# Building a mixture-of-experts route table with choices innermost in 16 bits, and splitting expert weights per group

## The chip, the cores and the metric

The kernel runs on one core of one Trainium2 chip. The metric is the device time of one execution in microseconds (us), lower is better. The engines are TensorE (PE in the profile, PEld for its weight loads), VectorE (DVE), ScalarE (ACT), GpSimd (POOL) and SyncE (SP), which issues most of the DMAs.

## The reference, cut to what matters

Six layers follow one another on x of 8 x 512 tokens with 128 features: expert layer, gated scan layer, the same expert layer again, token-shift layer, causal attention, token-shift layer. The change touches the expert layer, which occurs twice:

```
h      = layernorm(x)                      # per token, eps 1e-5
logits = h @ gate_w                        # 8 experts
top_vals, top_idx = top_k(logits, 2)
mult1, mult2 = softmax over the logits that lie within 2 % of the chosen one, taken at the chosen one
w      = sum over both choices of mult * one_hot(choice)
out    = sum_e w[t,e] * (silu(h @ w1[e]) * (h @ w3[e])) @ w2[e]      # F = 512
x      = x + 0.5 * out
```

## The kernel before, in words

Tokens lie in X as 32 tiles of 128 (partition = token in the tile). One expert layer is `route` followed by `run_experts`; the weighted rows are added to X at the start of the next layer. Each of these is a block in which every engine has its own program, and a block ends with a barrier of all engines.

`route(k)`, k = 0 for the first expert layer and 1 for the second:

- DVE takes statistics of all 32 tiles (`stats`, L168), then 22 small instructions make mean and reciprocal root (`finish`, L178 to L207), then 32 instructions write the normalised tiles XN (L300). For k = 0 it first waits for the whole of X.
- For each batch b of 4 tiles, PE transposes XN into TP (`turn`, L411), ACT copies TP to XT (L390), PE multiplies by the gate weights into LG (L421). PE's order is turn(b+1) and then the gate matmuls of b.
- DVE then picks both choices of every token (L307 to L325), PE counts how many tokens before this one took the same expert (RK, L427 and L428), and DVE turns that into a slot number for each of the 64 choices in a partition (32 tiles x 2). Each expert's slots are padded to groups of 256; there are 39 groups, so 78 tiles of slots.
- The slot to token table: DVE splits a slot into HIGH (slot tile) and LOW (row), and builds one-hot tables in bf16: TILE1 (L355, 64 choices x 78), ROW1 (L364, 64 choices x 128, in four pieces). TILEX holds TILE1 times the token's partition (L360, DVE) and TILE1 times its tile number (L450, POOL). 64 matmuls (L436), one for each choice, accumulate ROW1 transposed times TILEX in INV. DVE makes TOKEN of it (L378 to L381), and the block ends.
- For k = 0 alone, the weights w1 and w3 of all experts are split once: ACT writes the high parts (L395), then POOL the low parts (L447), one instruction for each of w1 and w3.

`run_experts`: for each of the 39 groups, POOL gathers 256 rows by TOKEN (L498), PE transposes them (L592), ACT and DVE split them into high XH and low XL (L561, L514), PE makes gate and up projections, each as high x high, low weight x high, high x low (L601, L602, L605), ACT applies silu, DVE multiplies (L521), PE projects down (L622), ACT copies out (L572), SP stores. The weights of group i+1 are copied to WC by DVE in `weights(i + 1)` (L508) before `hidden(i, 0)`; all four tables (high and low of w1 and w3) go in one instruction of 2048 elements. `low_x(i + 1)` (L514) comes after `hidden(i, 0)`. In the first 8 groups DVE also runs a piece of `token_weights` (L530 to L540) after `hidden(i, 1)`. The third matmul of a group (the first L605 of m_gp) waits for low_x.

The order on every engine is the order in which the code is written; there is no scheduler. X, the constant table CT (with iota, partition and tile numbers) and the weights arrive through one SP queue in the order X, CT, gate, w1, w3.

Of the kernel before, what the change touches and what calls it, by code (L numbers as in the profile page):

```python
# [18 lines left out]
P = 128  # L19
# [8 lines left out]
SLOT_TILES = SPANS * SPAN  # L28
EPS_LN, EPS_RMS = 1e-5, 1e-6
# [71 lines left out]
def build_macaron(nc, x, consts, gate_w, w1, w3, w2, vecs, conv_diag, in_proj, head_mix, out_proj, ffn_w, w_qkv, head_rows, w_o, masks, out):  # L101
    with ExitStack() as ctx:
# [111 lines left out]
        def experts(k):  # L214
# [4 lines left out]
            with ExitStack() as inner:  # L219
                loaded = {s: sem(f"{n}{s}_loaded") for s in ("x", "table", "gate", "w1", "w3", "w2", "rest")} if k == 0 else None  # L220
# [9 lines left out]
        def route(k, n, loaded, EID, TOKEN, AL, NUM, PR, M, exp_done):  # L230

            with ExitStack() as c:
                ln = layernorm(n + "ln", c, tiles=TILES, halves=1)
# [16 lines left out]
                HIGHB, LOWB = (sb(n + s, [P, TILES, 2], BF16, c) for s in ("HIGHB", "LOWB"))  # L250
                TILE1 = sb(n + "TILE1", [P, TILES, 2, SLOT_TILES], BF16, c)
                TILEX = sb(n + "TILEX", [P, TILES, 2, 2, SLOT_TILES], BF16, c)
                ROW1 = sb(n + "ROW1", [P, TILES, 2, P], BF16, c)
# [5 lines left out]
                (xn_ready, turned, xt_ready, logits_done, num_ready, choice_ready, ranks_done, route_link, tiles_ready,  # L259
                 rows_ready, inverse_done, xn_stored) = (sem(n + s) for s in (  # L260
                    "xn_ready", "turned", "xt_ready", "logits_done", "num_ready", "choice_ready", "ranks_done",
                    "route_link", "tiles_ready", "rows_ready", "inverse_done", "xn_stored"))
                tile_t = sem(n + "tile_t")
                if k == 0:
                    w_high = sem(n + "w_high")
# [5 lines left out]
                with nc.Block() as block:  # L271
                    @block.sync
                    def _(sp):
                        if k == 0:
                            sp.dma_start(X[:], x_tok).then_inc(loaded["x"], 16)
                            sp.dma_start(CT[:, 0:SCAN_TABLES], consts[:, 0:SCAN_TABLES]).then_inc(loaded["table"], 16)
                            sp.dma_start(GW[:], gate_w).then_inc(loaded["gate"], 16)
                            sp.dma_start(WS[:, :, 1, :], w1.rearrange("e p f -> p e f")).then_inc(loaded["w1"], 16)
                            sp.dma_start(WS[:, :, 3, :], w3.rearrange("e p f -> p e f")).then_inc(loaded["w3"], 16)

# [4 lines left out]
                        if k == 0:  # L285
                            sp.dma_start(W2[:], w2.rearrange("e (c p) d -> p e c d", p=P)).then_inc(loaded["w2"], 16)
                            sp.dma_start(CT[:, SCAN_TABLES:], consts[:, SCAN_TABLES:]).then_inc(loaded["rest"], 16)
                            sp.dma_start(VEC[:], vecs).then_inc(loaded["rest"], 16)
                            sp.wait_ge(loaded["w2"], 16)
# [4 lines left out]
                    def _(dve):  # L294
                        if k == 0:
                            dve.wait_ge(loaded["x"], 16)
                        ln.stats(dve, 0, 0, lambda u: X[:, u, :])
                        ln.finish(dve, nc.vector, 0, 0)
                        for t in range(TILES):
                            nc.vector.tensor_scalar(XN[:, t, :], X[:, t, :], ln.mean(0, t), ln.rstd(0, t), ALU.subtract,  # L300
                                                    ALU.mult).then_inc(xn_ready, 1)
# [8 lines left out]
                        def first_of(dst, src, m):  # L310
# [41 lines left out]
                        nc.vector.tensor_copy(HIGHB[:], HIGH[:])  # L352
                        ch.link(nc.vector.tensor_copy(LOWB[:], LOW[:]))

                        ch.link(nc.vector.tensor_tensor(  # L355
                            TILE1[:], HIGHB[:].unsqueeze(3).broadcast_to([P, TILES, 2, SLOT_TILES]),
                            IOTA[:, 0:SLOT_TILES].unsqueeze(1).unsqueeze(1).broadcast_to([P, TILES, 2, SLOT_TILES]),
                            ALU.is_equal))
# [25 lines left out]
                    def _(act):  # L384
                        nc.scalar.preload_act_table(ACT.Exp)
                        for b in range(B):
# [4 lines left out]
                        if k == 0:  # L391
# [10 lines left out]
                    def _(pe):  # L402
# [28 lines left out]
                        pe.wait_ge(tile_t, 1)  # L431
                        for t in range(TILES):
                            if t % TPP == 0:
                                pe.wait_ge(rows_ready, t // TPP + 1)
                            for j in range(2):
# [1171 lines left out]
```

## Time and profile before

| | us |
|---|---|
| median of 3 runs | 1444.79 (1442.81 to 1449.39) |
| profiled execution, device time | 1451.07 |
| its span, first to last instruction | 1449.3 |
| first expert layer: route, experts | 0 to about 102, about 102 to 299 |
| second expert layer: route, experts | 510 to about 584, about 584 to 781 |

| engine | busy us | share |
|---|---|---|
| PE | 1046.4 | 72% |
| PEld | 776.7 | 54% |
| DVE | 889.2 | 61% |
| ACT | 529.7 | 37% |
| POOL | 468.9 | 32% |

These shares are means over layers with different limits, so each place that the change touches has to be read by itself. A row of the timeline gives the start in us, the time from the first start to the last end of a run of equal instructions, the engine and the line, the operation with what it writes and reads, its shape, how many there are, and in brackets how long the engine was idle before and what ended that.

### The profile page before, as it was taken

The numbers are of one execution on the slowest core, as the hardware profiler recorded it, in microseconds if no ns is written. First come the engines' busy times: TensorE is split into PE (matmuls) and PEld (weight loads), VectorE is DVE, ScalarE is ACT, GpSimd is POOL, SyncE is SP. The second block draws the span as 40 slices with busy tenths as digits, with TensorE's granted clock in tenths as the row PEclk, the third lists the DMA queues.
The fourth block names the chain that finished last, engine by engine and source line by source line (L and its number), as shares of the span: only waits on it lengthen the run. The fifth ranks groups of instructions, "written<-read, shape, count | busy, mean of one in ns | idle before, by whom it ended". The sixth has DMA issues, their size and how long they took to land. (4 is left out here: it accounts for less than half of the span.)

```text
span 1449.3 us, 20705 instructions
## 1 busy us (share of the span) xinstructions
PE 1046.4 (72%) x6676; PEld 776.7 (54%) x6676; DVE 889.2 (61%) x1950; ACT 529.7 (37%) x1026; POOL 468.9 (32%) x646
## 2 busy tenths in 40 slices
PE   3229999936656551799995565579878888889585
PEld 3219999932322251799995344235444444445254
DVE  5786656525888659565653784545555655656375
ACT  1203333323344310233332232245554544545432
POOL 0436555337776102655542774010110110100000
PEclk9999999977788655899998687789999999999878
DMA  8102222211010020222221111433233233232002
GB/s 275 53 5 61 54 58 52 45 51 37 20 28 15 0 59 0 51 53 56 56 52 41 53 51 52 124 98 120 67 110 121 68 110 110 76 101 80 19 1 58
DMA packets 83428, 92.13 MB, mean 64 GB/s; under 512 B 20480, under 2 KB 53504, under 8 KB 83264
## 3 DMA queue, kind: packets, MB, share of 16 engines
q1 hardware_dynamic: 74240, 72.23, 16.8%
q0 software_dynamic: 9088, 18.63, 5.5%
q8 instruction: 55, 0.90, 0.3%
q14 instruction: 45, 0.37, 0.1%
HBM read 61.19 MB, written 30.67 MB: 63 GB/s over the span
## 5 line engine op out<-in xcount | busy, mean ns | idle before, releaser
L1338 ACT ACTIVATE a_PT<-a_scoret 128x512 f32<-128x512 f32 x320 | 184.3, 601 | 208.0 <-PE a_scoret L1432 107.1
L498 POOL DMA_INDIRECT m_XB<-xs_scratch,m_TOKEN x156 | 198.0, 1269 | 171.7 <-PE m_xp L592 116.4
L1232 DVE TENSOR_REDUCE a_RAW<-a_score 128x4 f32<-128x1024 f32 x128 | 155.3, 1219 | 147.9 <-PE a_score L1422 116.4
L521 DVE TENSOR_TENSOR m_H<-m_up,m_G 128x512 f32<-128x512 f32 x156 | 107.2, 687 | 135.5 <-issue 122.9
L1432 PE MATMUL a_scoret<-a_QPAD,a_K 128*128 128x512 f32 x320 | 158.2, 495 | 34.1 <-ACT a_PT L1338 31.9
L1419 PE MATMUL a_score<-a_KPAD,a_Q 128*128 128x512 f32 x320 | 157.1, 497 | 28.0 <-DMA a_KPAD<-qk_scratch 25.9
L658 POOL DMA_INDIRECT c_GB<-ys_scratch,SLOT x128 | 123.9, 968 | 99.7 <-issue 35.7
L622 PE MATMUL m_yp<-W,m_H 128*128 x1248 | 152.2, 275 | 1.9 <-DVE m_H L521 1.9
L622 PEld LDWEIGHTS m_yp<-W,m_H 128*128 128x128 f32 x1248 | 146.2, 192 | 2.3 <-issue 2.3
L566 ACT ACTIVATE m_G<-m_gp 128x512 f32<-128x512 f32 x156 | 93.2, 598 | 147.0 <-PE m_gp L605 146.2
L508 DVE CAST m_WC<-WS 128x2048 fp32r x78 | 96.8, 1241 | 20.9 <-PE m_up L605 6.1
L178 POOL TENSOR_TENSOR a_ln_m<-a_ln_ST 128x4 f32<-128x4 f32 x8 | 1.6, 203 | 321.9 <-DVE a_ln_ST L168 321.9
L601 PE MATMUL m_up<-m_XH,m_WC 128*128 128x256 f32 x312 | 101.4, 325 | 0.0
L1432 PEld LDWEIGHTS a_scoret<-a_QPAD,a_K 128*128 128x128 f32 x320 | 63.4, 199 | 65.3 <-ACT a_PT L1338 54.8
L601 PE MATMUL m_gp<-m_XH,m_WC 128*128 128x256 f32 x312 | 89.7, 287 | 0.9 <-ACT m_XH L561 0.9
L605 PE MATMUL m_gp<-m_XL,m_WC 128*128 128x256 f32 x312 | 89.4, 286 | 0.0
L602 PE MATMUL m_gp<-m_XH,m_WC 128*128 128x256 f32 x312 | 89.3, 286 | 0.0
L602 PE MATMUL m_up<-m_XH,m_WC 128*128 128x256 f32 x312 | 88.6, 284 | 0.0
L605 PE MATMUL m_up<-m_XL,m_WC 128*128 128x256 f32 x312 | 88.5, 284 | 0.0
L1419 PEld LDWEIGHTS a_score<-a_KPAD,a_Q 128*128 128x128 f32 x320 | 65.7, 207 | 39.1 <-DMA a_KPAD<-qk_scratch 18.4
L1448 PE MATMUL a_ctxp<-a_PT,a_V 128*32 128x512 f32 (+3 forms) x1024 | 80.1, 455 | 0.0
L572 ACT ACTIVATE m_Y<-m_yp 128x256 f32<-128x256 f32 x78 | 29.9, 384 | 97.0 <-PE m_yp L622 97.0
(306 smaller groups left out, 2207.2 us busy)
## 6 DMA issues: line engine op xcount, KB each, us to landing
ys_scratch<-m_Y SPq DMA_DIRECT2D x78, 128.0 KB, 1.8
qk_scratch<-a_HI SPq DMA_DIRECT2D x32, 256.0 KB, 3.1
a_Q<-qk_scratch SPq DMA_DIRECT2D x32, 256.0 KB
a_K<-qk_scratch SPq DMA_DIRECT2D x32, 256.0 KB
a_KPAD<-qk_scratch SPq DMA_DIRECT2D x128, 48.0 KB
a_QPAD<-qk_scratch SPq DMA_DIRECT2D x128, 48.0 KB
WS<-in_w_dram SPq DMA_DIRECT2D x2, 2048.0 KB, 12.6
xs_scratch<-m_XN SPq DMA_DIRECT2D x16, 256.0 KB, 2.4
```

The lines of the kernel that those rows point to most:

```text
L498: nc.gpsimd.indirect_dma_start(XB[:, i % IN, t, :], None, XS, bass.IndirectOffsetOnAxis(ap=TOKEN[:, at:at + 1], axis=0)).then_inc(rows_in[ ...
L508: nc.vector.tensor_copy(WC[:, i % 2:i % 2 + 1], WS[:, bass.ds(expert, 1)]).then_inc(w_ready, 1)
L521: nc.vector.tensor_tensor(H[:, i % 2, half, :], up[half][:], G[:, half, :], ALU.mult).then_inc(h_ready, 1)
L601: nc.tensor.matmul(part, WC[:, i % 2, high, rows], x_high, start=True, stop=False)
L602: nc.tensor.matmul(part, WC[:, i % 2, low, rows], x_high, start=False, stop=False)
L605: last = nc.tensor.matmul(part, WC[:, i % 2, high, rows], x_low, start=False, stop=True)
L622: last = nc.tensor.matmul(yp[i % 2][:, t * D:(t + 1) * D], H[:, i % 2, f // 2, at:at + P], W2[:, bass.ds(expert, 1), f, :], start=(f == 0) ...
L658: nc.gpsimd.indirect_dma_start(GB[:, at, :], None, YS, bass.IndirectOffsetOnAxis(ap=SLOT[j][:, t:t + 1], axis=0)).then_inc(fetched[at], 16)
L1232: nc.vector.tensor_reduce(out.rearrange("p o j -> p (o j)"), read, axis=AX.XY, op=ALU.max).then_inc(max_done, 1)
L1338: nc.scalar.activation(PT[:, s % 2, u, :], scoret[u % 2][:], ACT.Exp, scale=SCALE).then_inc(exp_done, 1)
L1419: last = nc.tensor.matmul(bank, Q[:, s % 2, qt * P:(qt + 1) * P], KPAD[:, s % 2, :, kb * P:(kb + 1) * P], start=True, stop=(qt != kb))
L1432: last = nc.tensor.matmul(scoret[u % 2][:], K[:, s % 2, kb * P:(kb + 1) * P], QPAD[:, s % 2, :, qt * P:(qt + 1) * P], start=True, stop=(qt ...
```

## The change

- X is loaded in four pieces, with a semaphore each. Statistics, `finish` and XN run over two halves of 16 tiles; the first half waits for two pieces. DVE also waits for its own `finish` before it writes XN.
- ACT writes two new tables for k = 0, ahead of the first XT: COUNT (0 to 127, each repeated 64 times, bf16) and TILEB (tile number of each choice, bf16). They stay for k = 1.
- TILE1, TILEX and ROW1 have the 64 choices innermost, and all operands of the table instructions but the partition number are bf16. The product with the tile number moves from POOL to DVE; POOL does nothing in `route`.
- The 64 matmuls take `ROW1[:, :, i]` and `TILEX[:, :, :, i]`, whose neighbouring elements lie 64 elements (128 bytes) apart in a partition.
- WS holds only the two original weight tables. `weights(i)` copies 1024 elements with rounding (w1, w3), waits for that, and subtracts: 1024 elements of low parts.

```
-                ln = layernorm(n + "ln", c, tiles=TILES, halves=1)
+                HALF = TILES // 2
+                ln = layernorm(n + "ln", c, tiles=HALF, halves=2)
...
-                TILE1 = sb(n + "TILE1", [P, TILES, 2, SLOT_TILES], BF16, c)
-                TILEX = sb(n + "TILEX", [P, TILES, 2, 2, SLOT_TILES], BF16, c)
-                ROW1 = sb(n + "ROW1", [P, TILES, 2, P], BF16, c)
+                TILE1 = sb(n + "TILE1", [P, SLOT_TILES, CHOICES], BF16, c)
+                TILEX = sb(n + "TILEX", [P, 2, SLOT_TILES, CHOICES], BF16, c)
+                ROW1 = sb(n + "ROW1", [P, P, CHOICES], BF16, c)
...
-                            sp.dma_start(X[:], x_tok).then_inc(loaded["x"], 16)
+                            for q in range(PIECES):
+                                some = slice(q * TPP, (q + 1) * TPP)
+                                sp.dma_start(X[:, some, :], x_tok[:, some, :]).then_inc(x_in[q], 16)
...
+                        for h in range(2):
+                            if k == 0:
+                                for q in range(h * PIECES // 2, (h + 1) * PIECES // 2):
+                                    dve.wait_ge(x_in[q], 16)
+                            ln.stats(dve, h, h, lambda u: X[:, h * HALF + u, :])
+                            ln.finish(dve, nc.vector, h, h)
+                            dve.wait_ge(ln.ready, h + 1)
+                            for u in range(HALF):
...
+                        if k == 0:
+                            act.wait_ge(loaded["table"], 16)
+                            nc.scalar.activation(TILEB[:].rearrange("p (t j) -> p t j", j=2),
+                                                 TILENO.unsqueeze(2).broadcast_to([P, TILES, 2]), ACT.Copy).then_inc(counts_ready, 1)
+                            nc.scalar.activation(COUNT[:], IOTA.unsqueeze(2).broadcast_to([P, P, CHOICES]),
+                                                 ACT.Copy).then_inc(counts_ready, 1)
...
-                            for i, name in enumerate(("w1", "w3")):
-                                act.wait_ge(loaded[name], 16)
-                                nc.scalar.activation(WS[:, :, 2 * i, :].bitcast(F32R), WS[:, :, 2 * i + 1, :],
-                                                     ACT.Copy).then_inc(w_high, 1)
...
+                        ch.link(nc.vector.tensor_tensor(TILE1[:], HIGHB[:].unsqueeze(1).broadcast_to(by_tile),
+                                                        COUNT[:, 0:SLOT_TILES, :], ALU.is_equal))
+                        nc.vector.tensor_scalar(TILEX[:, 0], TILE1[:], CT[:, CONST["partition"]], None,
+                                                ALU.mult).then_inc(tile_t, 1)
+                        nc.vector.tensor_tensor(TILEX[:, 1], TILE1[:], TILEB[:].unsqueeze(1).broadcast_to(by_tile),
+                                                ALU.mult).then_inc(tile_t, 1)
                         for q in range(PIECES):
+                            some = slice(q * CHOICES // PIECES, (q + 1) * CHOICES // PIECES)
                             nc.vector.tensor_tensor(
+                                ROW1[:, :, some], LOWB[:, some].unsqueeze(1).broadcast_to([P, P, CHOICES // PIECES]),
+                                COUNT[:, :, some], ALU.is_equal).then_inc(rows_ready, 1)
...
+                            last = nc.tensor.matmul(INV[:].rearrange("p a b -> p (a b)"), ROW1[:, :, i],
+                                                    TILEX[:, :, :, i].rearrange("p a b -> p (a b)"),
+                                                    start=(i == 0), stop=(i == CHOICES - 1))
...
-                            for i in range(2):
-                                pool.wait_ge(w_high, i + 1)
-                                nc.gpsimd.tensor_tensor(WS[:, :, 2 * i + 1, :], WS[:, :, 2 * i + 1, :], WS[:, :, 2 * i, :],
-                                                        ALU.subtract)
-                        pool.wait_ge(tiles_ready, 1)
-                        nc.gpsimd.tensor_tensor(
-                            TILEX[:, :, :, 1, :], TILE1[:],
...
-                            nc.vector.tensor_copy(WC[:, i % 2:i % 2 + 1], WS[:, bass.ds(expert, 1)]).then_inc(w_ready, 1)
+                            whole = WS[:, bass.ds(expert, 1)]
+                            nc.vector.tensor_copy(WC[:, i % 2:i % 2 + 1, G1:G3 + 1], whole).then_inc(w_high, 1)
+                            dve.wait_ge(w_high, i + 1)
+                            nc.vector.tensor_tensor(WC[:, i % 2:i % 2 + 1, L1:L3 + 1], whole,
+                                                    WC[:, i % 2:i % 2 + 1, G1:G3 + 1].bitcast(F32),
+                                                    ALU.subtract).then_inc(w_ready, 1)
```

How the instructions move, at two places. The first is VectorE at the tables of the first route, before:

```order
L352 CAST m_HIGHB<-m_HIGH 128x64 [waits m0_route_link]
L353 CAST m_LOWB<-m_LOW 128x64
L355 TENSOR_TENSOR m_TILE<-m_HIGHB,CT 128x4992 [waits m0_route_link]
L360 TENSOR_SCALAR m_TILEX<-m_TILE,CT 128x64x78 [waits m0_route_link]
L364 TENSOR_TENSOR m_ROW<-m_LOWB,CT 128x2048 [waits m0_route_link]
L364 TENSOR_TENSOR m_ROW<-m_LOWB,CT 128x2048 x3
```

and now:

```order
L363 CAST m_HIGHB<-m_HIGH 128x64 [waits m0_route_link]
L364 CAST m_LOWB<-m_LOW 128x64
L369 TENSOR_TENSOR m_TILE<-m_HIGHB,COUNT 128x4992 [waits m0_counts_ready,m0_route_link]
L371 TENSOR_SCALAR m_TILEX<-m_TILE,CT 128x4992 [waits m0_route_link]
L373 TENSOR_TENSOR m_TILEX<-m_TILE,TILEB 128x4992
L377 TENSOR_TENSOR m_ROW<-m_LOWB,COUNT 128x128x16 x4
```

One instruction of 4992 elements is added on VectorE, and ROW1 is now written in runs of 16. The second place is VectorE at the start of the experts, from the weights of group 1 to the first piece of token_weights (TENSOR_LOAD fetches the expert's number), before:

```order
L480 TENSOR_LOAD m_EID
L480 ISA x2
L508 ISA
L508 COPY m_WC<-WS 128x2048
L521 TENSOR_TENSOR m_H<-m_up,m_G 128x512 [waits m0_u_done,m0_silu_done]
L514 TENSOR_TENSOR m_XL<-m_xp,m_XH 128x256 [waits m0_high_ready]
L521 TENSOR_TENSOR m_H<-m_up,m_G 128x512 [waits m0_u_done,m0_silu_done]
L530 TENSOR_TENSOR m_KEEP<-m_AL,m_M 128x256
```

and now:

```order
L477 TENSOR_LOAD m_EID
L477 ISA x2
L506 ISA
L506 COPY m_WC<-WS 128x1024
L508 TENSOR_TENSOR m_WC<-WS,m_WC 128x1024 [waits m0_w_high]
L523 TENSOR_TENSOR m_H<-m_up,m_G 128x512 [waits m0_u_done,m0_silu_done]
L516 TENSOR_TENSOR m_XL<-m_xp,m_XH 128x256 [waits m0_high_ready]
L523 TENSOR_TENSOR m_H<-m_up,m_G 128x512 [waits m0_u_done,m0_silu_done]
L532 TENSOR_TENSOR m_KEEP<-m_AL,m_M 128x256
```

A copy of half the size and a subtraction stand where one copy stood, ahead of m_H and m_XL; so it is in all 39 groups of both layers.

## Rows read from the trace of the kernel before

**Rows 1.** Timeline of the first route (columns as told above).

```profile
0.79 0.87 SPq L275 DMA_DIRECT2D X<-in_x_dram  x1
1.71 5.52 SPq L276 DMA_DIRECT2D CT<-in_consts_dram  x1
...
10.97 6.28 DVE L168 BATCH_NORM_STATS2 m_ln_ST<-X 128x6 f32<-128x128 f32 x32 [10.97 <-DMA X<-in_x_dram]
...
22.01 8.29 DVE L300 TENSOR_SCALAR m_XN<-X,m_ln_m,m_ln_v 128x128 f32<-128x128 f32 x32
...
24.39 0.60 ACT L390 ACTIVATE m_XT<-m_TP 128x512 f32<-128x512 f32 x1 [22.39 <-PE m_TP L411]
...
31.68 1.09 PE L411 MATMUL m_TP<-CT,m_XN 128*128 128x128 f32 x4
...
43.46 0.42 DVE L307 COPY m_L<-m_LG 128x256 f32<-128x256 f32 x1 [13.16 <-PE m_LG L421]
...
74.94 5.36 DVE L355 TENSOR_TENSOR m_TILE<-m_HIGHB,CT 128x4992 bf16<-128x4992 bf16 x1
```

**Rows 2.** Timeline of the second route, the same two stretches.

```profile
510.13 6.28 DVE L168 BATCH_NORM_STATS2 m_ln_ST<-X 128x6 f32<-128x128 f32 x32 [1.63 <-PEq L1532]
...
542.48 0.42 DVE L307 COPY m_L<-m_LG 128x256 f32<-128x256 f32 x1 [13.02 <-PE m_LG L421]
```

**Rows 3.** DMA issues: KB each, us from issue to landing.

```profile
CT<-in_consts_dram SPq DMA_DIRECT2D x1, 548.0 KB, 10.6
```

**Rows 4.** One stretch: engines' busy us (count), granted clock, DMA share, GB/s.

```profile
3.00:4.00 1.00, 0.00 (x0) 0.00 (x0) 0.00 (x0) 0.00 (x0) 0.00 (x0) 1.00 0.85 279
```

**Rows 5.** Timeline of the first route while GpSimd subtracts.

```profile
40.66 7.11 ACT L395 ACTIVATE WS<-WS 128x4096 fp32r<-128x4096 f32 x2
44.35 17.77 POOL L447 TENSOR_TENSOR WS<-WS 128x4096 f32<-128x4096 f32 x2 [43.92 <-ACT WS L395]
44.37 9.09 DVE L311 TENSOR_TENSOR m_Q<-m_L,m_M 128x256 f32<-128x256 f32 x1
```

**Rows 6.** Timeline of the second route, the tables.

```profile
556.83 5.36 DVE L355 TENSOR_TENSOR m_TILE<-m_HIGHB,CT 128x4992 bf16<-128x4992 bf16 x1
562.32 8.52 POOL L450 TENSOR_TENSOR m_TILEX<-m_TILE,CT 128x4992 bf16<-128x4992 bf16 x1 [66.23 <-DVEq L359]
562.33 9.83 DVE L360 TENSOR_SCALAR m_TILEX<-m_TILE,CT 128x4992 bf16<-128x4992 bf16 x1
572.20 8.90 DVE L364 TENSOR_TENSOR m_ROW<-m_LOWB,CT 128x2048 bf16<-128x2048 bf16 x4
...
574.63 3.78 PE L436 MATMUL m_INV<-m_TILEX,m_ROW 128*128 128x156 bf16 x32 [24.11 <-DVE m_ROW L364]
...
581.15 1.27 PE L436 MATMUL m_INV<-m_TILEX,m_ROW 128*128 128x156 bf16 x16 [0.94 <-DVE m_ROW L364]
...
583.08 0.20 DVE L381 CAST m_TOKEN<-m_TOKENF 128x78 uint32<-128x78 f32 x1
```

**Rows 7.** Timeline of the second route, a copy written 128 bytes apart.

```profile
550.56 0.59 DVE L329 COPY m_TOT<-m_RK 128x256 f32<-128x256 f32 x1 [1.16 <-PE m_RK L428]
```

**Rows 8.** Timeline of the first experts, a group with a piece of token_weights.

```profile
121.13 1.25 DVE L508 CAST m_WC<-WS 128x2048 fp32r x1 [0.76 <-PE m_up L605]
...
122.90 0.41 DVE L514 TENSOR_TENSOR m_XL<-m_xp,m_XH 128x256 fp32r<-128x256 f32 x1
```

**Rows 9.** The same on TensorE: the matmuls that wait for m_XL.

```profile
118.86 0.28 PE L605 MATMUL m_gp<-m_XL,m_WC 128*128 128x256 f32 x1
...
123.73 0.28 PE L605 MATMUL m_gp<-m_XL,m_WC 128*128 128x256 f32 x1
```

**Rows 10.** Stretches of route and experts (columns: us, PE, PEld, DVE, ACT, POOL, clock, DMA, GB/s).

```profile
150.00:180.00 30.00, 30.00 (x261) 30.00 (x260) 18.97 (x27) 11.45 (x25) 16.44 (x13) 1.00 0.21 54
...
557.00:575.00 18.00, 0.37 (x4) 0.40 (x5) 17.82 (x4) 0.00 (x0) 8.52 (x1) 0.50 0.00 0
575.00:585.00 10.00, 5.95 (x63) 5.17 (x60) 8.38 (x12) 1.21 (x1) 0.56 (x1) 0.84 0.00 0
```

More of the change, by code:

```diff
@@ L28 @@
 SLOT_TILES = SPANS * SPAN
+CHOICES = 2 * TILES
 EPS_LN, EPS_RMS = 1e-5, 1e-6
@@ L219, in experts @@
             with ExitStack() as inner:
-                loaded = {s: sem(f"{n}{s}_loaded") for s in ("x", "table", "gate", "w1", "w3", "w2", "rest")} if k == 0 else None
+                loaded = {s: sem(f"{n}{s}_loaded") for s in ("table", "gate", "w13", "w2", "rest")} if k == 0 else None
                 EID = sb(n + "EID", [1, SPANS], I32, inner)
@@ L288, in _ @@
                             sp.dma_start(VEC[:], vecs).then_inc(loaded["rest"], 16)
+                            sp.wait_ge(loaded["w13"], 32)
                             sp.wait_ge(loaded["w2"], 16)
@@ L294, in _ @@
                     def _(dve):
[L295 to L301, printed above, removed]
+                        for h in range(2):
[6 more added lines that the diff above has]
+                            for u in range(HALF):
+                                t = h * HALF + u
+                                nc.vector.tensor_scalar(XN[:, t, :], X[:, t, :], ln.mean(h, u), ln.rstd(h, u), ALU.subtract,
+                                                        ALU.mult).then_inc(xn_ready, 1)
                         ch = Chain(dve, route_link)
@@ L351, in _ @@
                         ch.link(nc.vector.tensor_scalar(LOW[:], SLOTI[:], P - 1, None, ALU.bitwise_and))
[L352 to L358, printed above, removed]
@@ L359, in _ @@
-                        dve.sem_inc(tiles_ready, 1)
-                        ch.link(nc.vector.tensor_scalar(TILEX[:, :, :, 0, :], TILE1[:], CT[:, CONST["partition"]], None,
-                                                        ALU.mult))
+                        nc.vector.tensor_copy(HIGHB[:], flat(HIGH))
+                        ch.link(nc.vector.tensor_copy(LOWB[:], flat(LOW)))
+                        if k == 0:
+                            dve.wait_ge(counts_ready, 2)
+                        by_tile = [P, SLOT_TILES, CHOICES]
@@ L429, in _ @@
                                          stop=True).then_inc(ranks_done, 1)
[L431 to L435, printed above, removed]
-                                last = nc.tensor.matmul(INV[:].rearrange("p a b -> p (a b)"), ROW1[:, t, j, :],
-                                                        TILEX[:, t, j].rearrange("p a b -> p (a b)"),
-                                                        start=(t == 0 and j == 0), stop=(t == TILES - 1 and j == 1))
-                        last.then_inc(inverse_done, 1)
-                    @block.gpsimd
-                    def _(pool):
-                        if k == 0:
-                            for i in range(2):
-                                pool.wait_ge(w_high, i + 1)
-                                nc.gpsimd.tensor_tensor(WS[:, :, 2 * i + 1, :], WS[:, :, 2 * i + 1, :], WS[:, :, 2 * i, :],
-                                                        ALU.subtract)
-                        pool.wait_ge(tiles_ready, 1)
-                        nc.gpsimd.tensor_tensor(
-                            TILEX[:, :, :, 1, :], TILE1[:],
-                            TILENO[:].unsqueeze(2).unsqueeze(3).broadcast_to([P, TILES, 2, SLOT_TILES]),
-                            ALU.mult).then_inc(tile_t, 1)
+                        pe.wait_ge(tile_t, 2)
+                        for i in range(CHOICES):
+                            if i % (CHOICES // PIECES) == 0:
+                                pe.wait_ge(rows_ready, i // (CHOICES // PIECES) + 1)
+                            last = nc.tensor.matmul(INV[:].rearrange("p a b -> p (a b)"), ROW1[:, :, i],
+                                                    TILEX[:, :, :, i].rearrange("p a b -> p (a b)"),
+                                                    start=(i == 0), stop=(i == CHOICES - 1))
+                        last.then_inc(inverse_done, 1)
         def run_experts(n, EID, TOKEN, AL, NUM, PR, M):
@@ L1542, in build_macaron @@
         with ExitStack() as experts_ctx:
-            WS = sb("WS", [P, E, 4, FF], F32, experts_ctx)
+            WS = sb("WS", [P, E, 2, FF], F32, experts_ctx)
             W2 = sb("W2", [P, E, FC, D], F32, experts_ctx)
             GW = sb("GW", [P, E], F32, experts_ctx)
+            COUNT = sb("COUNT", [P, P, CHOICES], BF16, experts_ctx)
+            TILEB = sb("TILEB", [P, CHOICES], BF16, experts_ctx)
             experts(0)
```

26 lines of the change are left out of this document (12 added, 14 removed).

## Prediction, made before the changed kernel was run

> **What bounds the kernel now.** I read the page's shares first and left them: the change lives in two routes of some 91 and 73 us and in 2 x 39 expert groups, each with its own limit. So I read the timeline of both routes, then the windows, then the experts' waits.
>
> Both routes are chains in which one engine works and the others wait. The first: X lands, DVE starts its statistics at 10.97, XN begins at 22.01 and the first logits reach DVE at 43.46 [rows 1]. From there DVE works alone until TOKEN. The second route does the same from 510.13 to 542.48 [rows 2]. Two things stand out. From L307 to L355 the first route takes 74.94 - 43.46 = 31.48 us, the second 556.83 - 542.48 = 14.35, with the same instructions [rows 1, 2, 6]: in the first, a DVE instruction of 256 elements takes 9.09 us beside GpSimd's subtraction [rows 5]. And the tables, from L355 to the end of L381, take 583.28 - 556.83 = 26.45 us, in which DVE is busy throughout, L360 ending (572.16) only 1.3 us after GpSimd's L450 (570.84) that started with it [rows 6].
>
> In the experts TensorE is the bound: 30.00 of 30 us busy at full clock, DVE 18.97 [rows 10]. A group takes 123.73 - 118.86 = 4.87 us [rows 9].
>
> **The split of the weights.** ACT's L395 and GpSimd's L447 go, and POOL has nothing left in the routes, so the two DVE instructions that sat out L447 fall to their usual length. Since all between L307 and L355 stays, the first route's stretch becomes the second's: 31.48 - 14.35 = 17.1 us saved. No other work covers it; I give it no range worth naming.
>
> The price is in the groups. The copy halves: 1.25 us for 2048 elements, of which 1024 cost half the slope of L355 (5.36 us for 4992 against 0.41 for 256, so 1.05 ns an element, halved for a copy), leaves 0.70 [rows 6, 8]. The subtraction of 1024 elements costs 0.41 + 768 x 1.05 ns = 1.21, and the wait between some 0.05. So 1.96 for 1.25: 0.7 us more before each m_H and m_XL. In most groups DVE idles 11 of 30 us, that is 1.8 of 4.87 a group [rows 10], and it costs nothing. In a group with the two larger pieces of token_weights, m_XL ends at 123.31 and the matmul that needs it starts at 123.73 [rows 8, 9]: 0.4 of cover, so about 0.4 us of stall; with the next group shifted alike it repeats. That is four of the first eight groups (the other four have shorter pieces), in both layers: 8 x 0.4 = 3.2 us lost. From both sides: 0 if the sequencer has room I don't see, 8 if all sixteen groups with pieces lost 0.5.
>
> **X and statistics in halves.** Bytes move at 279 GB/s from about 3.0 [rows 4], so 1 MB lands near 3.0 + 3.7 + 0.5 = 7.2, against 10.97 for two. Statistics of 16 tiles are 3.14 us, `finish` about 4.6 (22.01 - 17.25 = 4.76 for 32 tiles; its instructions are mostly fixed cost), XN 0.26 a tile, 4.15 for 16 [rows 1]. The second half now pays `finish` again: its first four tiles are ready at 7.2 + 3.14 + 4.6 + 4.15 + 3.14 + 4.6 + 1.04 = 27.9. Batch 4's transposes stood at 31.68 and the logits were complete 11.8 us after that [rows 1]. So L307 comes at 27.9 + 11.9 = 39.8, not 43.46: 3.7 saved. ACT's new table is the other leg: CT lands at 1.71 + 10.6 = 12.3 [rows 1, 3]; 8192 elements cost what the two of L395 did, 7.1 [rows 5]; TILEB 0.2; so XT can start at 19.6, and from there to L307 it was 43.46 - 24.39 = 19.1 [rows 1]: 38.7. The DVE leg is the later by 1.1 us. If COUNT took twice as long, 7 us would go there, a loss of 2.3 for 3.7. In the second route X is there already: 20.7 + 11.9 = 32.6 after its start, against 32.35 [rows 2]: 0.2 lost. Net 3.5, bounds -3 to 5.
>
> **The tables.** L360 alone costs about 1.3 us, what is left of its 9.83 after L450 ended [rows 6]: four elements per cycle of the 1.05 ns. No two-source instruction with all operands in 16 bits is in the trace. Its price lies between that (0.26 ns an element, 1.3 us for 4992) and today's (5.36). TILE1 2.8, TILEX 1.4 and 2.7, the first quarter of ROW1 1.2: 8.1 us from L355 until TensorE can start. From the last matmul to TOKEN 0.9 remains. The old 26.45 becomes 9.0 + the matmuls.
>
> The Trainium skill has a price for this doubling (VectorE: DVE Perf Modes, the perf-mode tier table): for 2048 elements its `tensor_tensor` takes 1224 ns in bf16 and 2293 in fp32. By it TILE1 would come to about 2.8 us; no row here can show it.
>
> The 64 matmuls then stop hiding behind DVE. Today 16 take 1.27 us, 0.08 each, at the higher clock, and 0.127 in the first quarters at the lower: the granted clock is 0.50 before them and 0.84 in the stretch that holds them [rows 6, 10]. Were reads 128 bytes apart free, 64 would take about 6.4 us, some of them at 1.2 GHz. But they may not be. The nearest row is a DVE copy of 256 elements written 128 bytes apart: 0.59 us against 0.42 for L307, equally from PSUM [rows 2, 7], 0.66 ns more an element, its rate 1.6 times worse. By the factor, 6.4 becomes 10.2 us; by the sum (156 columns x 0.66 = 0.10 each) 12.8; half the speed would be 12.8 too. I take the factor, 10.2 (0.16 each). A route saves 26.45 - 9.0 - 10.2 = 7.2, two 14.5.
>
> The Trainium skill speaks against the new layout (SBUF — State Buffer, the note on SBUF cachelines): lines are 16 bytes, two hits in a line are needed for full speed, and an access that crosses to a new line each time pays. Every element of both operands does so now. The DVE row agrees in kind; the page has no figure. Without that rule the matmuls would be 6.4 us, and the total 7.6 less than I forecast.
>
> **The sum.** 17.1 + 3.5 + 14.5 - 3.2 = 31.9. Against the profiled execution's 1451.07: 1419.2. That execution stands 6.3 above the median of the three, so for the median I forecast 1444.79 - 31.9 = 1413.
>
> **The rivals.** With c for the time of one matmul and its weight load, the saving is 17.4 + 2 x 17.45 - 128 c.
>
> - Free reads: c = 0.10, saving 39.5, 1405. For it: TensorE loads and multiplies today at the pace of its columns. Against it: the DVE row. 26 in 100.
> - Two sources in 16 bits stay at one element per 1.05 ns. The four tables then take 5.4 + 1.4 + 5.3 + 2.3 before TensorE starts: 6.3 us later in each route, total saving 19.3, 1425. For it: a zero step lies on one operand, and no row shows the faster rate. Against it: L360. 8 in 100.
> - Dearer reads that overlap: c between 0.2 and 0.35, saving 26.7 to 7.5, 1418 to 1437. If the two operands' fetches follow one another at DVE's strided 1.7 ns an element (0.59 - 0.15 over 256) [rows 7] for 156 columns, c = 0.27 and the time is 1427. 10 in 100.
> - Slower than before: weight load (128 columns) and moving operand (156) both pay that and don't overlap: c = 284 x 1.7 ns = 0.48, saving -9.1, 1454. It decides from c = 52.3/128 = 0.41 on. For it: both operands are strided. Against it: today PEld and PE are busy in the same microseconds, 5.17 and 5.95 of 10 [rows 10]. 4 in 100.
> - The experts' added 0.7 us doesn't stay under TensorE in ordinary groups, for a reason the rows don't show, such as the second dynamic address: 0.2 us x 78 = 16 lost, 1429. 4 in 100.
>
> My forecast, c from 0.12 to 0.20 with the rest as above, has 48 in 100: 1407 to 1418.
>
> **How the numbers follow.** Range: 1402 (free reads, and the experts losing nothing) to 1428 (one-element sources, or c near 0.27). What is outside is mostly slower. No change that a measurement can tell from this kernel is within 0.5%, 7.2 us. A saving below 7.2 needs c above 0.35 or two mishaps at once: same 0.03, slower 0.03, faster 0.94.
>
> **What the profile after would show.** L322 at 0.42 us in the first route and no POOL row there. XT from about 19.6, L318 at about 39.8. TILE1 2.8, TILEX 1.4 and 2.7 us, ROW1 1.2 a quarter. Then the INV matmuls in one run without DVE waits: 10 us by my forecast, 6.4 if free, 17 or more by the dearer ones. From L369 to TOKEN 19 us. In the experts an idle TensorE of 0.4 us in groups 2, 3, 6 and 7 and still 4.87 between groups after that. I am wrong if L369 or L377 keep today's length, if TensorE's idle time recurs in all groups, or if XT waits for COUNT longer than DVE's second half takes.

## The result, and the profile after

The changed kernel takes 1435.72 us (median of 6 runs, 1434.54 to 1438.44), the kernel before beside it 1445.91 (6 runs, 1442.81 to 1450.25). The ratio is 0.9928, with a 95% interval of 0.9907 to 0.9948: a saving of 7.5 to 13.4 us. Forecast were 1413 us and a saving of 31.9; 1435.7 is outside the range of 1402 to 1428. The direction was right, and about a third of the gain came.

The two profiled executions differ by more than the medians: 1451.07 against 1436.53, spans 1449.3 against 1434.7. The stages below are read from these two traces, so they add up to 14.6 us and not to 10.2. Each time is the distance between two starts or ends in the traces.

| stage, us | before | after | change |
|---|---|---|---|
| start to the first logits at DVE | 43.46 | 39.85 | -3.61 |
| first logits to the tables | 31.48 | 14.33 | -17.15 |
| tables to the end of TOKEN | 26.45 | 28.45 | +2.00 |
| TOKEN to the second route (experts 1 and what follows) | 408.74 | 409.70 | +0.96 |
| second route: statistics to logits | 32.35 | 32.41 | +0.06 |
| second route: logits to the end of TOKEN | 40.80 | 42.76 | +1.96 |
| from there to the end (experts 2 and what follows) | 866.02 | 867.20 | +1.18 |

The timeline of the changed kernel, first route, which answers to [rows 1, 5, 6] (columns as there):

```profile
7.36 3.19 DVE L169 BATCH_NORM_STATS2 m_ln_ST<-X 128x6 f32<-128x128 f32 x16 [7.36 <-DMA X<-in_x_dram]
...
12.40 7.01 ACT L402 ACTIVATE COUNT<-CT 128x8192 bf16<-128x8192 f32 x1
...
19.32 1.06 ACT L408 ACTIVATE m_XT<-m_TP 128x512 f32<-128x512 f32 x2
...
39.85 0.42 DVE L318 COPY m_L<-m_LG 128x256 f32<-128x256 f32 x1 [8.78 <-PE m_LG L433]
40.76 0.42 DVE L322 TENSOR_TENSOR m_Q<-m_L,m_M 128x256 f32<-128x256 f32 x1
...
54.18 2.76 DVE L369 TENSOR_TENSOR m_TILE<-m_HIGHB,COUNT 128x4992 bf16<-128x4992 bf16 x1
56.98 1.52 DVE L371 TENSOR_SCALAR m_TILEX<-m_TILE,CT 128x4992 bf16<-128x4992 bf16 x1
58.41 2.75 DVE L373 TENSOR_TENSOR m_TILEX<-m_TILE,TILEB 128x4992 bf16<-128x4992 bf16 x1
61.08 4.62 DVE L377 TENSOR_TENSOR m_ROW<-m_LOWB,COUNT 128x2048 bf16<-128x2048 bf16 x4
...
62.45 19.33 PE L447 MATMUL m_INV<-m_TILEX,m_ROW 128*128 128x156 bf16 x64 [14.56 <-DVE m_ROW L377]
...
81.88 0.24 DVE L390 COPY m_TOKENF<-m_INV 128x78 f32<-128x78 f32 x1 [14.91 <-PE m_INV L447]
```

The reader is to see three things. L322 takes 0.42 us where L311 took 9.09. The four tables are made fast: 2.76 us for what took 5.36, and TensorE starts 8.3 us after L369. Then 64 matmuls take 19.33 us, 0.302 each, and DVE waits 14.91 us for them. It is the same in the second route:

```profile
539.06 2.76 DVE L369 TENSOR_TENSOR m_TILE<-m_HIGHB,COUNT 128x4992 bf16<-128x4992 bf16 x1
...
547.33 19.32 PE L447 MATMUL m_INV<-m_TILEX,m_ROW 128*128 128x156 bf16 x64 [14.55 <-DVE m_ROW L377]
...
567.30 0.20 DVE L393 CAST m_TOKEN<-m_TOKENF 128x78 uint32<-128x78 f32 x1
```

The windows of the changed kernel over these matmuls (columns as in [rows 10]) give the clock:

```profile
547.00:552.00 5.00, 4.67 (x16) 2.89 (x17) 4.78 (x9) 0.00 (x0) 0.00 (x0) 0.50 0.00 0
552.00:566.70 14.70, 14.64 (x50) 8.35 (x48) 0.00 (x0) 0.00 (x0) 0.00 (x0) 0.50 0.00 0
```

PE counts as busy for 14.64 of 14.70 us, and yet the granted clock is 0.50, that is 1.2 GHz, from the first matmul to the last. In the kernel before it was 0.84 in the stretch with the last matmuls [rows 10]. In the first route the same view gives 1.00, for the same 64 matmuls in the same time:

```profile
70.00:81.80 11.80, 11.77 (x40) 6.69 (x38) 0.00 (x0) 0.00 (x0) 0.00 (x0) 1.00 0.00 0
```

Which of the two levels the first route really had, and how much of this "busy" is TensorE waiting for its operands, the first experiment tells.

In the experts, the window that answers to the first of [rows 10], and two groups of lines of the changed kernel's page (line, engine, tiles, count | busy us, mean ns | idle before):

```profile
150.00:180.00 30.00, 30.00 (x261) 30.00 (x260) 21.25 (x30) 11.50 (x25) 12.69 (x12) 1.00 0.20 55
```

```profile
L508 DVE TENSOR_TENSOR m_WC<-WS,m_WC 128x1024 fp32r<-128x1024 f32 x78 | 95.6, 1225 | 2.7
...
L506 DVE CAST m_WC<-WS 128x1024 fp32r x78 | 55.2, 708 | 21.1 <-PE m_up L607 5.3
```

DVE is busier by 2.28 us in 30, and TensorE still has no gap. The price shows only in the first groups, on TensorE (timeline of the changed kernel; here it stands idle 0.41 us until m_XL is written):

```profile
100.66 0.28 PE L604 MATMUL m_gp<-m_XH,m_WC 128*128 128x256 f32 x1
101.35 0.39 PE L607 MATMUL m_gp<-m_XL,m_WC 128*128 128x256 f32 x1 [0.41 <-DVE m_XL L516]
```

### The profile page after: what moved, and what is told of

The parts are those of the page before. It is cut to its first block and busy times, and to the rows that moved or that the text cites. A ratio compares the mean times of both kernels' runs of the same rounds, so it can differ in the third digit from the quotient of the medians.

```text
span 1434.7 us, 20800 instructions
## 1 busy us (share of the span) xinstructions
PE 1067.8 (74%) x6643; PEld 786.7 (55%) x6676; DVE 906.9 (63%) x2080; ACT 529.2 (37%) x1026; POOL 401.6 (28%) x642
## 5 line engine op out<-in xcount | busy, mean ns | idle before, releaser
L495 POOL DMA_INDIRECT m_XB<-xs_scratch,m_TOKEN x156 | 167.0, 1070 | 352.4 <-POOLq L275 173.9
L1434 PE MATMUL a_scoret<-a_QPAD,a_K 128*128 128x512 f32 x320 | 156.7, 491 | 32.8 <-ACT a_PT L1340 31.9
L508 DVE TENSOR_TENSOR m_WC<-WS,m_WC 128x1024 fp32r<-128x1024 f32 x78 | 95.6, 1225 | 2.7
L607 PE MATMUL m_gp<-m_XL,m_WC 128*128 128x256 f32 x312 | 90.6, 290 | 0.9 <-DVE m_XL L516 0.7
L607 PE MATMUL m_up<-m_XL,m_WC 128*128 128x256 f32 x312 | 89.0, 285 | 0.0
L506 DVE CAST m_WC<-WS 128x1024 fp32r x78 | 55.2, 708 | 21.1 <-PE m_up L607 5.3
```

The lines of the kernel that those rows point to most:

```text
L495: nc.gpsimd.indirect_dma_start(XB[:, i % IN, t, :], None, XS, bass.IndirectOffsetOnAxis(ap=TOKEN[:, at:at + 1], axis=0)).then_inc(rows_in[ ...
L508: nc.vector.tensor_tensor(WC[:, i % 2:i % 2 + 1, L1:L3 + 1], whole, WC[:, i % 2:i % 2 + 1, G1:G3 + 1].bitcast(F32), ALU.subtract).then_inc ...
L607: last = nc.tensor.matmul(part, WC[:, i % 2, high, rows], x_low, start=False, stop=True)
L1434: last = nc.tensor.matmul(scoret[u % 2][:], K[:, s % 2, kb * P:(kb + 1) * P], QPAD[:, s % 2, :, qt * P:(qt + 1) * P], start=True, stop=(qt ...
```

## The experiments

I held theory A: the matmuls cost what they do because the moving operand's elements stand 128 bytes apart. Theory B: it is the weight load, whose 128 columns stand apart as well. Two other causes had to be kept apart from both, the low clock, and that some other part of the change ate the gain.

**probe.** The changed kernel with 13 bursts of 24 matmuls behind the 64 of the first route. Each burst reads both tables with its own steps (in elements of 2 bytes) and is of the size of the kernel's own matmuls.

```diff
+row = lambda g: flat_row[:, 0:P * g].rearrange("p (a g) -> p a g", g=g)[:, :, 0]
+tile = lambda g: flat_tile[:, 0:2 * SLOT_TILES * g].rearrange("p (a g) -> p a g", g=g)[:, :, 0]
+for _ in range(24):
+    nc.tensor.matmul(to, row(1), tile(1), start=True, stop=True)
...
```

> The changed kernel with 13 bursts of 24 extra matmuls after INV in the first route (128 weight columns, 156 moving columns, bf16, results unused), in which the step of either operand is 1, 2, 4, 8, 16 or 64 elements. Theory A (the moving operand is what is dear, an element in a line of its own each): steps 2 and 4 on either operand cost what step 1 does (0.07 to 0.08 us a matmul at the full clock), a moving operand at 8 and above 0.25 to 0.30, a weight operand at 8 and above with a moving step of 1 stays below 0.15. Theory B (the weight load is dear): the mirror image. Theory C (both, one behind the other): each alone some 0.15, together 0.30. If the cost grows with the step in proportion (rival to a line), 2 costs more than 1 already and 64 more than 16.

The timeline of the probe on TensorE. The lines are, by (weight step, moving step): L458 (1, 1), L460 (2, 1), L466 (16, 1), L468 (64, 1), L470 (1, 2), L472 (1, 4), L474 (1, 8), L476 (1, 16), L478 (1, 64), L480 (8, 8), L482 (64, 64):

```profile
81.15 3.24 PE L458 MATMUL m_TP<-m_TILEX,m_ROW 128*128 128x156 bf16 x24
84.22 1.78 PE L460 MATMUL m_TP<-m_TILEX,m_ROW 128*128 128x156 bf16 x24
...
89.08 1.80 PE L466 MATMUL m_TP<-m_TILEX,m_ROW 128*128 128x156 bf16 x24
90.72 2.39 PE L468 MATMUL m_TP<-m_TILEX,m_ROW 128*128 128x156 bf16 x24
92.95 1.84 PE L470 MATMUL m_TP<-m_TILEX,m_ROW 128*128 128x156 bf16 x24
94.63 3.52 PE L472 MATMUL m_TP<-m_TILEX,m_ROW 128*128 128x156 bf16 x24
97.97 6.82 PE L474 MATMUL m_TP<-m_TILEX,m_ROW 128*128 128x156 bf16 x24
104.62 6.96 PE L476 MATMUL m_TP<-m_TILEX,m_ROW 128*128 128x156 bf16 x24
111.40 6.53 PE L478 MATMUL m_TP<-m_TILEX,m_ROW 128*128 128x156 bf16 x24
117.75 6.93 PE L480 MATMUL m_TP<-m_TILEX,m_ROW 128*128 128x156 bf16 x24
124.50 7.38 PE L482 MATMUL m_TP<-m_TILEX,m_ROW 128*128 128x156 bf16 x24
```

From start to start, over 24, a matmul costs 0.068 us with weights at steps 2 and 16, and 0.093 with weights at step 64. With the moving operand at step 2 it costs 0.070, at 4 already 0.139, at 8 0.277, at 16 0.283, at 64 0.265. Theory A holds, and B is left with 0.025 us. The first burst, L458 with both operands contiguous, seems to contradict this with 0.128; that is the clock, as told below. A contiguous matmul at the higher level is in the kernel before: 16 in 1.27 us, less than 0.08 each [rows 6]. Over 156 columns the moving operand costs 0.45, 0.89, 1.78, 1.81 and 1.70 ns a column. At step 8 each element begins a new 16 bytes, at step 4 every second, at step 2 every fourth: 1.78 ns for every new 16 bytes, and steps of 1 and 2 hide it behind the columns themselves. Weights don't follow this: at step 16 (L466) each of the 128 columns begins a new 16 bytes too, and the burst costs nothing more. Why, no run shows. My expectation that a moving step of 4 costs nothing was wrong.

The windows of the probe settle the clock:

```profile
81.20:84.20 3.00, 3.00 (x25) 3.00 (x24) 0.68 (x3) 0.00 (x0) 0.00 (x0) 1.00 0.00 0
...
94.00:98.00 4.00, 4.00 (x37) 3.42 (x35) 0.00 (x0) 0.00 (x0) 0.00 (x0) 1.00 0.02 4
...
98.00:101.20 3.20, 3.20 (x14) 1.38 (x12) 0.00 (x0) 0.00 (x0) 0.00 (x0) 1.00 0.00 0
101.30:104.50 3.20, 3.20 (x13) 1.52 (x12) 0.00 (x0) 0.00 (x0) 0.00 (x0) 0.50 0.00 0
...
104.60:111.00 6.40, 6.40 (x24) 2.91 (x23) 0.00 (x0) 0.00 (x0) 0.00 (x0) 0.50 0.00 0
```

The burst with step 8 (from 97.97) begins at 1.00 and goes on at 0.50 from about 101.3: 12 weight loads in 3.20 us before, 12 in 3.20 us after. So the clock accounts for nothing of the 0.277, and the strided reads had this pace before the clock fell. The step of 64 was never run at the higher level.

The row from 81.20 needs care. It says 1.00, but L458 takes 0.128 a matmul there, which over 156 columns is the pace of 1.2 GHz, and from 84.22 on the same size takes 0.068 under the same 1.00. In the traces of the kernel before, pairs, row_strided and the probe the view says 1.00 up to the place where the pace first doubles, too; I read that stretch as the lower level. By this reading both routes of the changed kernel ran all of their 64 matmuls at 1.2 GHz, and so did most of the first 32 of the first route before (4.06 us, 0.127 each).

A contiguous matmul takes 0.128 at that level, one with both operands 128 bytes apart 0.302. So more than half of the time in which TensorE counts as busy there goes to fetching operands.

**pairs, fours.** All of the change is kept, but the choices are innermost only in groups of 2 (or 4), so that a matmul's elements stand 4 (or 8) bytes apart. The tables' instructions keep two, or four, neighbours in 16 bits, so VectorE should be as fast.

```diff
-TILE1 = sb(n + "TILE1", [P, SLOT_TILES, CHOICES], BF16, c)
-ROW1 = sb(n + "ROW1", [P, P, CHOICES], BF16, c)
+TILE1 = sb(n + "TILE1", [P, CHOICES // GT, SLOT_TILES, GT], BF16, c)
+ROW1 = sb(n + "ROW1", [P, CHOICES // GR, P, GR], BF16, c)
...
-nc.tensor.matmul(INV..., ROW1[:, :, i], TILEX[:, :, :, i]...
+nc.tensor.matmul(INV..., ROW1[:, i // GR, :, i % GR], TILEX[:, i // GT, :, :, i % GT]...
```

GR = GT = 2 is pairs, GR = GT = 4 is fours. COUNT shrinks with them, to 2 or 4 copies of each number instead of 64, so ScalarE writes it faster.

> The changed kernel with two choices innermost instead of 64 in all three tables and in COUNT (so neighbouring elements of a matmul's operands lie 4 bytes apart). If the step of 128 bytes is what made the 64 matmuls take 19.3 us: the matmuls fall to 6 to 8 us, VectorE's table instructions stay at 2.8, 1.5, 2.8 and about 1.2 us, COUNT takes 0.4 instead of 7.0 us, and each route is 11 to 13 us shorter: about 1412 us, 24 less than the changed kernel. Rival, VectorE's double rate needs long runs: TILE1 back to 5.4 us and ROW1 to 2.3 a quarter, which gives only some 12 us in all. Rival, any step but 1 is dear on TensorE: the matmuls stay above 12 us and the time above 1425.

> The changed kernel with four choices innermost (operands step 8 bytes). By the bursts a moving operand that steps 8 bytes takes 0.139 us a matmul, so the 64 matmuls take 8.9 us: some 3 us more in the second route and 1.5 in the first than with pairs, about 1413. If the line of 16 bytes is the unit (1.78 ns each time one is fetched), two elements share one here and VectorE's instructions stay as fast as with pairs. Rival: the step costs from 4 to 8 bytes nothing in the kernel because the clock is low at that point: 1409, as pairs.

Timeline of pairs, the first and the second route:

```profile
53.97 2.76 DVE L372 TENSOR_TENSOR m_TILE<-m_HIGHB,COUNT 128x4992 bf16<-128x4992 bf16 x1
...
60.87 4.62 DVE L387 TENSOR_TENSOR m_ROW<-m_LOWB,COUNT 128x2048 bf16<-128x2048 bf16 x4
62.23 7.34 PE L457 MATMUL m_INV<-m_TILEX,m_ROW 128*128 128x156 bf16 x64 [14.56 <-DVE m_ROW L387]
...
533.09 5.87 PE L457 MATMUL m_INV<-m_TILEX,m_ROW 128*128 128x156 bf16 x64 [14.55 <-DVE m_ROW L387]
```

Windows of pairs over the second of them:

```profile
533.00:536.00 3.00, 2.91 (x25) 2.94 (x26) 3.00 (x3) 0.00 (x0) 0.00 (x0) 0.55 0.00 0
536.00:539.00 3.00, 2.96 (x42) 2.75 (x39) 1.54 (x6) 0.00 (x0) 0.00 (x0) 1.00 0.00 0
```

Timeline of fours:

```profile
62.38 9.30 PE L457 MATMUL m_INV<-m_TILEX,m_ROW 128*128 128x156 bf16 x64 [14.56 <-DVE m_ROW L387]
...
537.20 9.28 PE L457 MATMUL m_INV<-m_TILEX,m_ROW 128*128 128x156 bf16 x64 [14.56 <-DVE m_ROW L387]
```

The tables are as fast as with 64 choices innermost (2.76, 4.62), and the matmuls fall from 19.3 to 7.34 and 5.87 us. That is 12.0 and 13.4 us, 25.4 of the 26.7 us between the medians of the changed kernel and pairs. The two routes differ by the clock alone: a matmul takes 0.13 at the lower level and 0.071 at the higher, and in the second route the clock rises to 1.00 after 2.6 us of them, in the first, by the pace, only after 5.9 (46 weight loads in the 5.70 us from 62.3). fours takes 0.143 a matmul from start to start at both levels. pairs takes 1409.04 us (5 runs, 1407.45 to 1413.05), ratio 0.9734 (0.9708 to 0.9759); fours 1413.44 (1410.06 to 1417.98), ratio 0.976 (0.9737 to 0.9783), at 0.145 a matmul, near the probe's 0.139. Both came out as theory A said. The time that the forecast named, 1413, is the one of fours; the layout that it was made for doesn't reach it.

**row_strided, tile_strided.** One operand each as in the changed kernel (64 innermost), the other in pairs, one run each.

```diff
-GR, GT = 2, 2
+GR, GT = 64, 2
```

and `2, 64` in the other.

> As pairs, but ROW1 (the weight operand) keeps 64 choices innermost, so only weight loads step 128 bytes. Theory B: the 64 matmuls take 17 to 19 us as in the changed kernel. Theory A: under 10 us. Theory C: about 10 us.

> As pairs, but TILE1 and TILEX (the moving operand) keep 64 choices innermost, so only the moving operand steps 128 bytes. Theory A: the 64 matmuls take 17 to 19 us. Theory B: under 10 us. Theory C: about 10 us.

Timeline of row_strided (weights 128 bytes apart), which took 1414.62 us, first and second route:

```profile
53.76 4.39 DVE L372 TENSOR_TENSOR m_TILE<-m_HIGHB,COUNT 128x4992 bf16<-128x4992 bf16 x1
...
63.65 7.19 PE L457 MATMUL m_INV<-m_TILEX,m_ROW 128*128 128x156 bf16 x64 [16.18 <-DVE m_ROW L381]
...
537.84 7.29 PE L457 MATMUL m_INV<-m_TILEX,m_ROW 128*128 128x156 bf16 x64 [16.18 <-DVE m_ROW L381]
```

Timeline of tile_strided (moving operand 128 bytes apart), 1435.34 us:

```profile
60.55 7.33 DVE L387 TENSOR_TENSOR m_ROW<-m_LOWB,COUNT 128x2048 bf16<-128x2048 bf16 x4
...
62.58 17.09 PE L457 MATMUL m_INV<-m_TILEX,m_ROW 128*128 128x156 bf16 x64 [15.22 <-DVE m_ROW L387]
```

Strided weights alone cost nothing in the first route (7.19 against 7.34) and 1.42 us in the second (7.29 against 5.87). Windows of row_strided over the second show what that difference is made of:

```profile
537.90:541.90 4.00, 4.00 (x32) 4.00 (x33) 3.97 (x7) 0.00 (x0) 0.00 (x0) 0.50 0.00 0
542.00:545.00 3.00, 3.00 (x34) 2.97 (x32) 0.33 (x2) 0.00 (x0) 0.00 (x0) 1.00 0.00 0
```

At 0.50 there are 33 weight loads in 4.00 us, 0.12 each as in pairs: the stride costs nothing. At 1.00 there are 32 in 3.00, 0.094 each, the probe's 0.093, against 0.071 in pairs. The rest of the 1.42 us is that the clock rose 4.1 us after the first matmul here and 2.6 us after it in pairs. The strided moving operand alone costs 0.267 a matmul of the 0.302; the 0.035 between them is the weights' share once both are strided. Each kernel has a side effect that I had not planned: COUNT has 64 copies side by side, and the table in pairs reads two of each. VectorE then needs 4.39 us for 2.76, and 7.33 for 4.62: 4.39 us over 2496 pairs is 1.76 ns a pair, and 7.33 us over 4096 pairs is 1.79: nearly the same price for every new 16 bytes, on another engine.

**weights_only, halves_only, tables_only.** The kernel before with one part of the change each. The diffs are the parts of the diff ahead of the prediction: the split of the weights in the groups (without L395 and L447), X and statistics in halves, and the tables with their matmuls, COUNT and TILEB.

> The kernel before with the per-group split of the weights alone (no ScalarE copy and no GpSimd subtraction in the first route, copy and subtraction on VectorE in every group). By the two traces: 17.1 us saved in the first route because the two VectorE instructions that sat beside GpSimd's subtraction fall from 9 to 0.42 us, 3.7 lost in the experts, where the groups of the first eight take 5.0 to 5.7 us instead of 4.87: net 13.4, about 1432. Rival (the stall beside GpSimd has another cause, such as the block's start): both instructions stay at 9 us and the kernel is 3 to 4 us slower than before.

> The kernel before with X in four pieces and statistics in two halves alone. Logits reach VectorE 3.6 us earlier in the first route and 0.1 later in the second: 3.5 us faster, about 1442, if nothing behind takes it back. Rival: without the new table ScalarE starts XT earlier (about 17), but the second half still decides, so no more than 4; if the saving is below 1, something behind the logits waits for another thing.

> The kernel before with the tables alone changed: 64 choices innermost in 16 bits, the product with the tile number on VectorE, COUNT and TILEB from ScalarE. If the price is the strided moving operand (19.3 us for 64 matmuls) and nothing else, L355's successor to TOKEN takes 28.4 us instead of 26.45 in both routes: 4.0 us slower than before, about 1450.5. Rival: in the changed kernel the tables cost more or less than this because of the other two parts; then the difference from before is not 4. The layout by itself would be no gain in either case, though VectorE's part falls from 24 to about 12 us.

Timeline of weights_only, VectorE behind the first logits:

```profile
44.45 0.42 DVE L311 TENSOR_TENSOR m_Q<-m_L,m_M 128x256 f32<-128x256 f32 x1
...
57.88 5.36 DVE L355 TENSOR_TENSOR m_TILE<-m_HIGHB,CT 128x4992 bf16<-128x4992 bf16 x1
```

Timeline of halves_only, the same place:

```profile
39.51 0.42 DVE L315 COPY m_L<-m_LG 128x256 f32<-128x256 f32 x1 [8.78 <-PE m_LG L429]
40.41 17.77 POOL L455 TENSOR_TENSOR WS<-WS 128x4096 f32<-128x4096 f32 x2 [39.98 <-ACT WS L403]
40.42 9.10 DVE L319 TENSOR_TENSOR m_Q<-m_L,m_M 128x256 f32<-128x256 f32 x1
```

Timeline of tables_only:

```profile
83.28 19.32 PE L445 MATMUL m_INV<-m_TILEX,m_ROW 128*128 128x156 bf16 x64 [14.55 <-DVE m_ROW L369]
...
103.26 0.20 DVE L385 CAST m_TOKEN<-m_TOKENF 128x78 uint32<-128x78 f32 x1
```

| part | median us | before beside it | ratio (95%) | route 1, 2 in the trace |
|---|---|---|---|---|
| weights_only | 1433.03 | 1446.47 | 0.9906 (0.9883 to 0.9929) | -17.1, 0.0 |
| halves_only | 1445.35 | 1446.47 | 0.9994 (0.9979 to 1.0009) | -3.9, 0.0 |
| tables_only | 1455.13 | 1448.81 | 1.0046 (1.0028 to 1.0063) | +2.1, +2.0 |

weights_only gives what was reckoned and accounts for the whole gain. The tables alone make the kernel slower, by 4.1 to 9.1 us by the ratio where 4.0 was expected and the trace shows 4.0 in the routes. halves_only is not settled: the trace has TOKEN 3.94 us earlier, as reckoned, but the ratio allows a saving of 3.0 us at most. Where that time goes back stays open. Single traces can't tell: from the last transposes of the second experts to the end, where all kernels have the same code, they differ by 8 us (674.1 in fours, 682.2 in tile_strided).

**pairs_tokens.** pairs, with the pieces of token_weights issued ahead of `hidden(i, 1)` instead of behind it, so that the longer DVE work of the first eight groups stands elsewhere in each group.

```diff
-hidden(i, 1)
 if i < 8:
     token_weights(i)
+hidden(i, 1)
```

> The kernel of the run pairs, with each piece of token_weights ahead of hidden(i, 1) instead of behind it. If the longer groups among the first eight come from VectorE's chain hidden, token_weights, weights, hidden, low_x, then the pieces now lie where VectorE waits for TensorE anyway, the groups return to 4.87 us, and about 3.5 us are saved against pairs. Rival: hidden(i, 1) is now late itself and TensorE waits there instead: no saving, or a loss of 1 to 3 us.

From the first to the last transposes the experts take 181.74 and 182.35 us, against 183.98 and 184.46 in pairs: 2.2 and 2.1 less, where 3.5 had been expected for both layers together, and from the third group on they follow one another at 4.87. The kernel takes 1405.67 us (5 runs, 1401.39 to 1409.89), ratio 0.972 (0.9694 to 0.9746). Its interval overlaps that of pairs, so the gain over pairs is shown by the traces of the experts alone. Both are faster than the changed kernel.

## Why the prediction failed

By its own formula, 17.4 + 2 x 17.45 - 128 c, the measured c of 0.302 us gives a saving of 13.6; the two profiled executions show 14.5, the medians 10.2. So one term was mis-sized, and the sum of the others stands in the trace. With the right c the forecast would have been 1431, which is outside the range too.

**The failed step: "I take the factor, 10.2 (0.16 each)".** The row of L329 [rows 7] gave two readings. One is the factor: a strided copy is 1.6 times slower. The other is the absolute price, 1.7 ns a strided element, and 156 of them are 0.27. I took the factor. A factor compares against the stream it was measured on, and L329's was a 32-bit copy at 1.05 ns an element; TensorE takes a column in 0.43 ns at 2.4 GHz (0.068 us over 156) and in 0.82 at 1.2 GHz (0.128). The price of a new 16 bytes is a time, 1.7 to 1.8 ns, and the moving operand pays the larger of this and its own pace. That is 0.267 of the 0.302 (tile_strided); the other 0.035 is the strided weights, which the forecast gave no term of their own. 0.302 instead of 0.16 (19.3 us for the 10.2) is 9.1 us a route, 18.2 in all: the saving by the formula falls from 31.9 to 13.6. The rival "Dearer reads that overlap" named this mechanism for the moving operand and 1427, with 10 in 100; it reached to 1437. With "half the speed would be 12.8 too" I had lent the middle value a second support that was no evidence.

**Within that step, the clock.** I let part of the matmuls run at the higher level, as before the change. In the second route the granted clock stayed at 0.50, and by the pace it was no higher in the first. It added nothing to the strided reads, as the burst with step 8 shows on both sides of its fall, but it hides the cause: a profile with PE busy and the clock at 1.2 GHz looks like a slow clock. In pairs, whose reads are nearly free, the clock does cost: 5.87 or 7.34 us for 64 matmuls that would take 4.5 at 0.071, my estimate from its own pace.

**The rule on lines.** The Trainium skill (SBUF — State Buffer, the note on SBUF cachelines) was right in kind, and I did not price it: lines of 16 bytes, at least two hits in one for full bandwidth, and a penalty when the access goes to a new line each time. Two hits a line are not enough for the moving operand here: at full clock 8-byte steps, two hits a line, took 0.139 us and 4-byte steps 0.070. The measurement decides.

**The split of the weights: right.** L322 at 0.42, and 14.33 us from the logits to the tables (54.18 - 39.85) for 14.35 forecast. The copy is 0.69 and the subtraction 1.23, 1.96 with the gap; forecast was 1.96. The experts lost 1.9 and 1.75 us (184.70 and 184.40 against 182.78 and 182.65), 3.7 for 3.2; a stall of 0.41 stands before L607. It isn't four equal stalls of 0.4, though: in the first layer the transposes of the groups, from the third on, follow one another after 5.68, 5.09, 4.88, 4.93, 5.23 and 5.03 us and then at about 4.87.

**X and statistics in halves: right in the trace.** L318 at 39.85 (forecast 39.8), XT at 19.32 (19.6), DVE the later leg (TensorE waits for XN before the transposes of batch 4); the second route's first part 32.41 (32.6). COUNT took 7.01 us as said. What it is worth in the medians stays open, as above.

**The tables: right on VectorE.** 2.76, 1.52, 2.75 and 1.2 a quarter of ROW1, forecast 2.8, 1.4, 2.7, 1.2. TensorE starts 8.3 us after L369 (forecast 8.1). Two sources in 16 bits do run at twice the rate, and the rival of 1425 falls. From L369 to TOKEN 28.4 us instead of 19.

**Still open.** The parts by their medians add to -13.4 - 1.1 + 6.3 = -8.2 us, the whole to -10.2; with intervals of some 3 us each that is no contradiction, and no interaction can be claimed. The profiled executions' 14.5 against the medians' 10.2 I put down to the spread of single runs: both are one sample each, and the 1451.07 of the kernel before lies above all six of its runs. The 3.4 us between the formula's 13.6 and the medians are not placed.

## What to carry to other kernels

When a layout is turned so that one engine reads neighbours, price the other engine's strided reads as a time per new 16 bytes, not as a factor on today's pace; the faster the reader's stream, the worse the factor. Before two short stretches of TensorE are compared, see when the clock rose in each. The innermost run need not be the whole dimension: two 16-bit neighbours gave VectorE its full rate here and left TensorE's reads almost free. And when a stage stops hiding behind another, measure it alone, since its busy time before says what it costs only for the old layout.

## What the runs showed of the hardware that I had not expected

- A new 16 bytes costs TensorE's moving operand 1.78 ns (step 8: 0.277 us over 156; 1.70 at step 64), and VectorE nearly the same (1.76 ns a pair in row_strided). Weights at steps up to 32 bytes load free, at 128 bytes a matmul takes 0.093 us for 0.068 at the higher clock and nothing more at the lower (0.12 to 0.13 in row_strided and pairs).
- TensorE counted as busy for 19 us at a granted clock of 0.50, and in the probe the clock fell from 1.00 to 0.50 within a strided burst without a change of its pace.
- Ahead of the first change in a trace the granted clock may not fit the pace: the probe's L458 took 0.128 us a matmul under a 1.00, L460 behind it 0.068 under the same 1.00.
- A DVE instruction of 4992 elements with a repeated operand (zero step in the middle) and a run of two 16-bit neighbours takes 2.76 us, no more than with 64 neighbours.
